# A convolutional attention and a column scan: the k rows of two of eight groups copied by VectorE in place of transfers

### What does this kernel compute?

```python
# x: (8, 64, 128, 32) float32, NHWC; _gn normalises each channel over its image
def attention(X):                       # on each row of the image
    q = _conv_same(X, Wq, bq)           # 3x3, dilation 2
    k = _conv_same(X, Wk, bk)
    v = _conv_same(X, Wv, bv)
    scores = jnp.einsum('bhqf,bhkf->bhqk', q, k)
    attn = jax.nn.softmax(scores, axis=-1)
    return jnp.einsum('bhqk,bhkf->bhqf', attn, v)

def scan(inputs):                       # over the 128 columns, from the last
    def step(h, xcol):
        g = jax.nn.relu(conv_col(xcol + h) + b)   # 5 taps along the height
        return (g, g)
    ...

x = x + attention(_gn(x))
x = x + scan(_gn(x))
```

### Which lines change?

For groups 0 and 7, VectorE copies the two 32-partition blocks of k in `kk` to the partitions of q, with two `tensor_copy` of 32x512 float16, and SyncE issues no `kk<-kk` for them. The copies of group 0 stand right after `copy_hi(0, 0)`, ahead of the split of the weights of v; those of group 7 stand after the row maximum of group 6. TensorE's instructions keep their order and wait for the new semaphore `k_near` in these two groups.

```diff
+K_BY_VECTOR = (0, NG - 1)
...
                 sp.wait_ge(qq_done, g + 1)
-                for j in range(2):
-                    sp.dma_start(kk[s][q[j]], kk[s][k[j]]).then_inc(k_moved[s], 16)
+                if g not in K_BY_VECTOR:
+                    for j in range(2):
+                        sp.dma_start(kk[s][q[j]], kk[s][k[j]]).then_inc(k_moved[s], 16)
                 sp.wait_ge(qkl_done, g + 1)
...
+            def k_to_q(g, s):
+                dve.wait_ge(qq_done, g + 1)
+                for j in range(2):
+                    q, k = slice(2 * C * j, 2 * C * j + C), slice(2 * C * j + C, 2 * C * (j + 1))
+                    nc.vector.tensor_copy(kk[s][q], kk[s][k]).then_inc(k_near, 1)
...
             copy_hi(0, 0)
+            k_to_q(0, 0)
             split_weights(for_v, 2)
...
             row_max(NG - 2, 0)
+            k_to_q(NG - 1, (NG - 1) % 4)
             normed(NG - 4, 0)
...
             def scores(g, s, quarter):
-                pe.wait_ge(k_moved[s], quarter * 32 + 32)
+                if g in K_BY_VECTOR:
+                    pe.wait_ge(k_near, 2 * K_BY_VECTOR.index(g) + 2)
+                else:
+                    pe.wait_ge(k_moved[s], 32 * sum(f not in K_BY_VECTOR for f in range(g % 4, g + 1, 4)))
```

More of the change, by code:

```diff
@@ L247, in build @@
         qk_mm = sem("qk_mm"); v_mm = sem("v_mm"); kk_done = sem("kk_done"); qk_done = sem("qk_done"); factors = sem("factors"); qk_factors = sem("qk_factors"); qkl_done = sem("qkl_done"); qk_scales = sem("qk_scales")
-        qq_done = sem("qq_done"); k_moved = [sem(f"k_moved{s}") for s in range(4)]; ql_moved = [sem(f"ql_moved{s}") for s in range(4)]; kl_moved = [sem(f"kl_moved{s}") for s in range(4)]; kl_by_pool = [sem(f"kl_by_pool{i}") for i in range(len(BY_POOL))]
+        qq_done = sem("qq_done"); k_moved = [sem(f"k_moved{s}") for s in range(4)]; ql_moved = [sem(f"ql_moved{s}") for s in range(4)]; kl_moved = [sem(f"kl_moved{s}") for s in range(4)]; k_near = sem("k_near"); kl_by_pool = [sem(f"kl_by_pool{i}") for i in range(len(BY_POOL))]
         v_done = sem("v_done"); s_mm = sem("s_mm"); max_done = sem("max_done"); near_halves = sem("near_halves"); shifted = sem("shifted"); shifted_half = sem("shifted_half")
```

### What did one profiled run look like?

One profiled execution on the slowest core, in us unless ns is written; L12 is line 12 of the kernel. 1 busy time (PEld: TensorE's weight loads), 2 busy tenths in 40 slices (PEclk: granted clock), 3 DMA queues, 4 the chain that ended last, 5 costly groups with the idle time before them and its releaser, 6 DMA issues.

```text
span 128.4 us, 5000 instructions; the slowest of 8 cores (126.2 to 128.4 us)
## 1 busy us (share of the span) xinstructions
PE 118.2 (92%) x2142; PEld 84.1 (66%) x1971; DVE 93.1 (72%) x401; ACT 87.8 (68%) x164; POOL 49.5 (39%) x93
## 2 busy tenths in 40 slices
PE   2998699969998999799899999999999999999991
PEld 2943245737767678688357777777777777777760
DVE  5887589477899799857776667776676767777662
ACT  4005798799888978695079697795959779595500
POOL 6980768736155574672251113130221313031200
PEclk9999999999999999999999999999999999999998
DMA  3999712212111111200000001001010100101101
GB/s 88 236 202 227 300 68 71 66 34 57 31 36 53 46 30 46 57 0 5 0 0 3 5 0 45 2 5 42 0 47 0 50 0 5 45 5 42 47 0 42
DMA packets 5546, 6.54 MB, mean 51 GB/s; under 512 B 1138, under 2 KB 3892, under 8 KB 5524
## 3 DMA queue, kind: packets, MB, share of 16 engines
q1 hardware_dynamic: 5332, 6.04, 17.6%
q0 software_dynamic: 192, 0.20, 0.6%
HBM read 3.57 MB, written 1.08 MB: 36 GB/s over the span
## 4 chain that ended last, share of the span: by engine, by line
PE 76%; DMA 10%; DVE 5%; issue 2%; SPq 2%; ACT 2%; DVEq 0%; ACTq 0%
PE ps_qk L1082 10%; DMA raw<-x_taps 8%; PE ps_t L1346 7%; PE ps_s L1346 7%; PE ps_v L1036 6%; PE ps_o L1346 4%; PE ps_qk L1346 4%; PE ps_x L1346 4%; PE ps_v L1346 4%; PE ps_o L1036 3%; DMA kk<-kk 2%; PE ps_s L1293 2%; PE ps_s L1111 2%; SPq L288 2%; PE ps_t L1293 2%
## 5 line engine op out<-in xcount | busy, mean ns | idle before, releaser
L393 POOL TENSOR_TENSOR qkl<-qk,qq 128x512 f16<-128x512 f32 x8 | 10.0, 1245 | 13.2 <-ACT qk L562 11.5
L1379 PEld LDWEIGHTS <-wsh 128*128 128x128 f16 x127 | 12.2, 96 | 0.0
L477 POOL TENSOR_TENSOR xrl<-xr,xrh 128x128 f16<-128x128 f32 x7 | 2.9, 419 | 24.1 <-ACT xr L637 24.1
L1371 PEld LDWEIGHTS <-wsh 128*128 128x128 f16 x127 | 12.1, 95 | 0.0
L913 DVE TENSOR_REDUCE nmax<-ps_s 128x8 bf16<-128x1024 f32 x8 | 9.7, 1218 | 2.1 <-PE ps_s L1111 2.1
L637 ACT ACTIVATE xlh<-xo,affine 64x128 f16<-64x128 f32 x15 | 9.1, 606 | 1.2 <-DVE affine L754 0.9
L480 POOL TENSOR_TENSOR xll<-xl,xlh 128x136 f16<-128x136 f32 x7 | 3.1, 442 | 14.5 <-ACT xl L637 14.5
L637 ACT ACTIVATE xl<-xo,affine 64x128 f32<-64x128 f32 x14 | 8.5, 604 | 0.2
L667 ACT ACTIVATE res<-xo,wtb 64x128 f32<-64x128 f32 x16 | 8.2, 514 | 0.3
L580 ACT ACTIVATE gst<-gst,eps 128x1 f32<-128x1 f32 x2 | 0.6, 296 | 11.1 <-DVE gst L731 11.1
L1036 PE MATMUL ps_v<-wh,xh 128*128 128x64 f16 x96 | 8.1, 193 | 0.0
(11 more groups left out here) (347 smaller groups left out, 517.6 us busy)
## 6 DMA issues: line engine op xcount, KB each, us to landing
raw<-x_taps SPq DMA_DIRECT2D x8, 256.0 KB, 10.4
out<-og SPq DMA_DIRECT2D x8, 132.0 KB, 1.8
xo<-x_rows SPq DMA_DIRECT2D x3, 256.0 KB, 3.4
kk<-kk SPq DMA_DIRECT2D x16, 32.0 KB, 1.9
qq<-qkl SPq DMA_DIRECT2D x16, 32.0 KB, 1.9
kl<-qkl SPq DMA_DIRECT2D x10, 32.0 KB, 1.9
wtb<-w_conv SPq DMA_DIRECT2D x1, 289.0 KB, 8.1
xo<-x_rows SPq DMA_DIRECT2D x2, 128.0 KB, 5.1
```

The source lines that it names most:

```text
L393: nc.gpsimd.tensor_tensor(qkl[s][:], qk[s % 2][:], qq[s][:], ALU.subtract).then_inc(qkl_done, 1)
L1371: nc.tensor.ldweights(wsh[:, 0, :])
L1379: nc.tensor.ldweights(wsh[:, 0, :])
```

### What were the times without the change?

| | |
|---|---|
| time, median of 3 runs | 129.7 us (129.09 to 130.26) |
| the profiled execution | 130.32 us, span of its slowest core 128.4 us |
| TensorE matmuls, busy | 118.2 us (92% of the span) |
| VectorE, busy | 93.1 us (72%) |
| ScalarE, busy | 87.8 us (68%) |
| GpSimd, busy | 49.5 us (39%) |
| transfers kk<-kk | 16 issues of 32 KB, 1.9 us to landing |
| `kk<-kk` in the chain that ended last | 2% of the span |

### What was predicted before the run?

TensorE was taken to bound the groups at both places, with the scan following in one dependent chain. The sum of -0.5 us (group 7), +0.5 us (group 0) and an uncertain -0.2 us gave 129.5 us, range 128.8 to 130.3.

### Faster or slower?

The edit cost 0.7% of the run time.

| | before | after |
|---|---|---|
| time, median | 129.77 us (129.09 to 130.91, 8 runs) | 130.66 us (130.27 to 131.13, 8 runs) |
| ratio, 95% interval | | 1.007 (1.0041 to 1.0098) |
| span of the slowest core, profiled | 128.4 us | 129.0 us |
| VectorE, busy | 93.1 us | 94.3 us |
| transfers kk<-kk | 16 | 12 |

The kernel is 0.9 us slower. First the front, in the timeline of the changed kernel on its slowest core (core 6, which runs some 0.8 us ahead of the core of the earlier trace rows here). The answers for VectorE, GpSimd and TensorE; columns as there.

A forecast was written before the change was run, and what follows sets the result against it.

The forecast's parts named there:

- The front loses 0.5 us: At group 0, two copies ahead of the weight split of v push it, and TensorE with it, by 0.5 us.
- Fewer transfers may shorten SyncE's issue of k for group 2: At SyncE's pair for group 2, 2.57 us to issue before: two transfers fewer may give back up to 0.7 us.
- Group 7 gains 0.4 to 0.6 us: At group 7, TensorE's 0.65 us idle before the scores goes, partly offset by VectorE's copies: 0.4 to 0.6 us gained.
- The forecast for the slower side: Front loses its full 0.5 to 0.6 us, VectorE's delay at group 7 leaves no gain there: 130.2 us.

### Why was the prediction wrong, point by point?

The main cause of the 0.9 us: at group 0 the two copies (0.60 us) push VectorE's weight split behind the start of a GpSimd subtraction, and an instruction of the split then waits until that subtraction has ended. The instruction takes 1.13 us in place of 0.35, so TensorE starts its product with the weights of v, and what follows it, 1.5 us later. At group 7 the change gains 0.4 us. Together that is about 1.1 us of lateness at the start of the scan, on the mean of the cores, and 0.9 us in the time.

- **Which part loses.** With group 7's copies alone the kernel takes 129.60 us against 129.93 before (ratio 0.9972, 0.9954 to 0.9990); with group 0's alone, 131.56 us (ratio 1.0132, 1.0116 to 1.0148). So the loss is at group 0 alone.
- **That it is the place.** With group 0's two copies behind the weight split the kernel takes 129.62 us (ratio 0.9981, 0.9961 to 1.0001), and TensorE's product with v starts when it did before.
- **That it is the meeting with GpSimd.** With GpSimd's subtraction held back until the split is done, the same instruction takes 0.35 us again. With only one of the two copies the split starts 0.43 us late and not 0.75, and yet v starts 1.14 us late: the split's first instruction escapes, and its second takes 1.12 us in place of 0.42. In the kernel before, that second instruction had started 0.19 us ahead of the subtraction, 18.33 beside 18.52 us, and within 0.01 us of that on every core. That was all the slack there was, and no wait is recorded when it is used up: the duration of the instruction grows.

The Trainium skill says in "SBUF — State Buffer", section "SBUF: two separate sides", that VectorE and GpSimd share one read and write port pair as an exclusive lock for a whole instruction, and that a VectorE instruction in a two-port mode, or one with two SBUF inputs beside a GpSimd instruction that reads SBUF, blocks until it is free. The traces agree on both kinds: 1.13 us for the one with one input tensor, 1.12 for the one with two. They agree also with what "VectorE: DVE Perf Modes" says in "Why PSUM operands drop a tier", that an operand in PSUM rules the two-port modes out: in the changed kernel an instruction that reads PSUM and one SBUF tensor, and so is of neither kind, started at 21.19 us inside GpSimd's subtraction of 20.50 to 21.66, took its usual 0.43 us.

The steps of the prediction:

- *The front loses 0.5 us, because the copies stand ahead of the weight split and TensorE has no slack there.* The place and the path were right, and the length of the copies nearly so (0.60 us measured for the pair, 0.5 forecast). The step that failed is the size of this term: the copies' length was taken as the whole delay, and GpSimd's subtraction was left out. Measured: v starts 1.53 us late. Of that, 0.75 us is the later start of the split (the copies' 0.60 us and the gaps beside them), and 0.78 us is the stretched instruction.
- *Fewer transfers may shorten SyncE's issue of k for group 2 and give back up to 0.7 us.* This failed too. On the mean of the cores the pair was issued in 1.75 us in place of 2.23 (on the two slowest cores, 1.76 in place of 2.57), and the scores of group 2 are only 1.01 us late, where those of group 0 were 1.48 us late. But having fewer transfers is not what shortened it: with group 0's copies behind the weight split, SyncE has the same two transfers fewer, starts this pair at 7.22 us after the start of group 1's convolution (7.03 in the kernel before, 8.50 in the changed one) and needs 2.22 us. On the mean of the cores this issue is shorter (1.75 to 2.03 us) only in the four kernels whose front is late; why is not shown. And what was won did not last. The scores of group 3 are late by 1.48 us again: the k and the low part of q that they need come down another chain, from ScalarE's exponentials of group 0 to its copy-out of group 3's convolution, and that copy-out began 1.4 us late (12.55 us after the start of group 1's convolution in place of 11.12, core 0). On the mean of the cores TensorE now waits 0.52 us ahead of these scores, in place of 0.08.
- *Group 7 gains 0.4 to 0.6 us, though its wait for the transfer is larger.* This held, at the lower end. The scores of group 7 come 0.99 us sooner after those of group 6 (2.77 in place of 3.76 us), and ScalarE's exponentials of group 6 as much sooner (3.59 us after those scores in place of 4.58), while VectorE's row maximum of group 7 comes a little later (4.35 in place of 4.22). 0.42 us are left at the scan; with these copies alone 0.37 us are left, and the time is 0.33 us shorter.
- *The forecast for the slower side*, 130.2 us, came by a full loss of 0.6 us in front and no gain at group 7. The measured way is another: the gain was kept, and the loss in front was more than twice that.

### What carries over to other kernels?

Before work is put ahead of a VectorE instruction, look not only at who waits for it but at what GpSimd does in the window into which it moves. Where a VectorE instruction of one of the two kinds named above starts inside a GpSimd instruction on SBUF, the price in these runs was the whole rest of the latter: one copy of 0.28 us made TensorE 1.14 us late, both copies 1.53 us, and both copies placed 1.8 us further on, behind an instruction that nobody waits for at that point, cost nothing that the time shows. An instruction that is long in one place and short in another, of the same shape, is the sign to look for in a trace.

### What did the runs show of the hardware that was not expected?

- A copy of 32x512 float16 by VectorE takes 0.28 us, a copy of 128x512 0.29 us: a quarter of the partitions saves nothing.
- The copies of group 7 meet GpSimd's subtraction too, and their length follows the overlap. In the changed kernel the pair took 0.60 us on the two cores where it started within 0.05 us of the subtraction's end, 0.66 us on the one where it started 0.20 us before it, and 0.77 to 0.79 us on the five where it started 0.31 or 0.32 us before it.
- The blocking works both ways. When VectorE's `xl` (0.69 us) had started 0.13 us ahead of it, at 18.30 us, GpSimd's subtraction took 1.58 us in place of 1.16 (in the kernel with that subtraction held back until the split is done).
- Delaying GpSimd so that one meeting is avoided produced two others, 1.25 us in place of 0.28 and 1.53 in place of 0.68, and in the execution shown a granted TensorE clock of 0.50 (1.2 GHz) for some 3 us, after TensorE had been busy for 2.11 of 4 us. The same core's span was 130.0 us, beside 127.4 to 128.6 for the others.
